# Projections of keys, queries and values moved between the batches of an attention, and part of the exponentials taken straight from PSUM

## The chip, the cores and the metric

One core of one Trainium2 chip runs the whole program. The metric is the device time of one execution in microseconds; of the kernel before there are three such times and one execution with a profile.

## What is computed

The input x has 16 batches of 100 rows and 256 columns, the context 16 batches of which the causal mask leaves the first 100 rows. There are 16 heads of 16 columns. The second part sends each row to 8 of 32 experts (4 of 8 groups are chosen first) and adds a shared expert.

```python
Q = layernorm(x) @ Wq + bq;  K = ctx @ Wk + bk;  V = ctx @ Wv + bv
scores = where(causal, Q K^T / sqrt(16), -inf)      # for each of 16 heads
x = x + softmax(scores) @ V @ Wo + bo
h = layernorm(x)
sc = sigmoid(h @ gate_w.T);  tki = top8(masked by groups(sc + gate_bias))
combine = 2.5 * normalised sc at tki
x = x + sum_e combine_e * (silu(h @ w_gate_e) * (h @ w_up_e)) @ w_down_e
      + (silu(h @ sh_gate.T) * (h @ sh_up.T)) @ sh_down.T
```

## The kernel before

Six queues are written out by hand, one block for each engine, with semaphores between them: SP (`sync`, all plain DMAs), POOL (`gpsimd`), ACT (`scalar`), DVE (`vector`), PE (`tensor`). Each engine works its list strictly in order; the order of a list is the only plan there is.

**Projections** (four groups of four batches, L792 to L842 on PE). For each group DVE takes the statistics (`group_stats`, L526 to L531), POOL the power -0.5 (L330), DVE normalises (L536), PE turns the rows (L811). Context, weights and turned rows are split in a high and a low part (ACT L390, L394, L412; POOL L332; DVE L542, L565) and each product is three matmuls of type f32r (`product`, L794, L800). Keys are stored twice, with the columns of even and of odd heads masked to zero (ACT L399, DVE L547), so that one matmul serves two heads; values get their bias on DVE (L555). All q, k and v stay in SBUF until the attention begins.

**Attention** (L844 to L950, one iteration for each batch i). PE: `turn(i,0)`, `turn(i,1)` (L875, transposes of the exponentials, four heads at a time), `scores(i+1)` (L849 the mask, L854 the products), `turn(i,2)`, `turn(i,3)`, `project(i-1)` (L918, waits for DVE's `ot`), `turn_rows(i-3)` (L928), `values(i)` (L901; L908 for the sums of the softmax). With `turn(i,0)` go the routing logits of batch i-4 (L861). DVE: the maximum of the scores (L579), four differences (L588, PSUM to SBUF), `residual(i-2)` with statistics (L597 to L605), `route` for a pair of batches in even iterations from 6 on (L630 to L660, some 20 instructions, each of which waits for the one before), the reciprocal of the sums and the scaled outputs (L614, L616), and in odd iterations from 7 on `positions_read` and `destinations` (L668 to L680), which writes a pair's list `dest` (L677). ACT: exponentials in place (L421), copies of turned tiles (L427), tanh of the logits (L444), the second norm (L432), turned rows (L437).

**Scatter.** POOL takes the power for batch B (L357) and then, for batch B-5, eight indirect DMAs (L362, "row stores"), each of which writes 100 rows of 1156 bytes to the experts' slots in DRAM. It waits for the pair's list (`dest_ready`) and, from batch 8 on, for the eight row buffers (XR). Route p, the list p and 16 row stores belong to the batches 2p and 2p+1.

**Behind the attention** PE works the shared expert (L965, L975) in eight parts between the last routings; then a table of tiles is made, and a loop over 132 tiles of 128 rows follows (L1025 on), with scatter-adds from POOL (L382), and the sum at the end. SP loads the experts' weights in six parts, at the end of the projections and behind each group of batches (L280 to L283).

```python
for B in range(NB):                      # POOL
    row_numbers(B)
    if B >= 5:
        rows_to_experts(B - 5)
```

## Time and profile before

| what | us |
|---|---|
| median of 3 runs (lowest, highest) | 660.82 (659.44, 664.47) |
| the profiled execution, its own time | 669.05 |
| its span, first to last instruction | 667.2 |
| first maximum of scores (DVE L579) | 49.90 |
| first row store (POOL L362) | 113.51 |
| last row store | 337.62 |
| first transpose of the tile loop (PE L1030) | 379.46 |

Over the span PE is busy 72%, DVE 52%, ACT 31%, POOL 56%. The page gives for each engine its busy time, then the span in 40 slices, the chain of waits that ended last, and groups of instructions by line: busy time and mean duration, and the idle time just before them with what ended it. A timeline row is start, duration, engine, line, operation, output <- inputs, count, and in brackets the idle time before it and what ended that; "remote" or "issue" stand where no instruction of the profile is seen to end it. PE's records come in pairs of a weight load (PEld) and a matmul; a plain f32 matmul is two records.

### The profile page before, as it was taken

The numbers are of one execution on the slowest core, as the hardware profiler recorded it, in microseconds if no ns is written. First come the engines' busy times: TensorE is split into PE (matmuls) and PEld (weight loads), VectorE is DVE, ScalarE is ACT, GpSimd is POOL, SyncE is SP. The second block draws the span as 40 slices with busy tenths as digits, with TensorE's granted clock in tenths as the row PEclk, the third lists the DMA queues.
The fourth block names the chain that finished last, engine by engine and source line by source line (L and its number), as shares of the span: only waits on it lengthen the run. The fifth ranks groups of instructions, "written<-read, shape, count | busy, mean of one in ns | idle before, by whom it ended". The sixth has DMA issues, their size and how long they took to land.

```text
span 667.2 us, 11613 instructions
## 1 busy us (share of the span) xinstructions
PE 482.2 (72%) x3088; PEld 358.4 (54%) x3089; DVE 344.0 (52%) x1022; ACT 206.0 (31%) x610; POOL 371.1 (56%) x324
## 2 busy tenths in 40 slices
PE   3997887595958663822046699999999999999402
PEld 3985565363636342411023387777777877787302
DVE  6857897455556552730011355555555655555216
ACT  3535562131314141100000054443443444354200
POOL 6640011727272727577720068888888888888800
PEclk9997995657576657876559899999999999999855
DMA  6258030352035303633437257778888888784055
GB/s 199 73 192 295 13 134 10 89 188 84 22 88 192 84 28 112 218 91 108 126 124 185 65 88 134 139 137 137 139 140 141 139 140 142 140 142 101 2 169 224
DMA packets 64792, 82.94 MB, mean 124 GB/s; under 512 B 14272, under 2 KB 53824, under 8 KB 64756
## 3 DMA queue, kind: packets, MB, share of 16 engines
q1 hardware_dynamic: 37556, 54.51, 27.2%
q0 software_dynamic: 27200, 27.98, 23.9%
q8 instruction: 19, 0.31, 0.2%
q14 instruction: 17, 0.14, 0.1%
HBM read 42.67 MB, written 43.93 MB: 130 GB/s over the span
## 4 chain that ended last, share of the span: by engine, by line
issue 26%; PE 25%; DMA 15%; DVE 11%; another core or an unknown queue 9%; POOL 8%; ACT 4%; POOLq 1%; SPq 1%; DVEq 0%; ACTq 0%
DMA sums<-ysb,tin 12%; POOL sums L382 7%; PE ps L875 4%; PE ps L800 3%; PE ps L965 3%; DMA fin<-sums 3%; PE ps L854 2%; PE ps L975 2%; PE ps L918 2%; PE ps L908 2%; PE ps L901 2%; PE ps L849 1%; DVE prob L588 1%; DVE rden L614 1%
## 5 line engine op out<-in xcount | busy, mean ns | idle before, releaser
L382 POOL DMA_INDIRECT sums<-ysb,tin x132 | 204.9, 1553 | 91.8 <-ACT ysb L501 55.7
L362 POOL DMA_INDIRECT slots<-xr,dest x128 | 127.3, 995 | 57.7 <-issue 36.8
L1039 PE MATMUL ps<-w_all,hts 128*128 x528 | 136.7, 381 | 8.6 <-issue 5.4
L1039 PEld LDWEIGHTS ps<-w_all,hts 128*128 128x128 f32 x528 | 99.0, 190 | 26.1 <-issue 12.8
L750 DVE COPY hts<-ps 128x256 f32<-128x256 f32 x132 | 55.9, 424 | 67.2 <-PE ps L1030 45.6
L501 ACT ACTIVATE ysb<-ps 128x256 f32<-128x256 f32 x132 | 50.7, 384 | 115.7 <-DMA sums<-ysb,tin 111.9
L1053 PE MATMUL ps<-w_all,ats 128*128 x264 | 84.7, 403 | 0.0
L357 POOL TENSOR_TENSOR rstd<-ve,cst 100x1 f32<-100x1 f32 x16 | 9.1, 567 | 95.1 <-DVE ve L605 95.1
L759 DVE SCALAR_TENSOR_TENSOR act_t<-opened_t,tin,ps 128x128 f32<-128x128 f32 x132 | 45.9, 348 | 21.0 <-DVE opened_t L754 13.9
L875 PE MATMUL ps<-cst,prob 100*100 100x100 f32 x256 | 42.3, 311 | 18.7 <-issue 13.4
L1030 PE MATMUL ps<-cst,tin 128*128 128x128 f32 x264 | 50.8, 275 | 2.6 <-issue 2.2
L754 DVE SCALAR_TENSOR_TENSOR opened_t<-opened_t,ps 128x128 f32<-128x128 f32 x132 | 37.3, 283 | 26.5 <-ACT opened_t L487 17.1
L875 PEld LDWEIGHTS ps<-cst,prob 100*100 100x100 f32 x256 | 30.9, 163 | 31.6 <-issue 20.6
L1030 PEld LDWEIGHTS ps<-cst,tin 128*128 128x128 f32 x264 | 36.0, 141 | 19.4 <-issue 7.6
L975 PE MATMUL ps<-sh_act,w_sh 128*128 128x400 f32 x32 | 16.9, 663 | 40.1 <-issue 28.0
L614 DVE RECIPROCAL rden<-ps 128x200 f32<-128x200 f32 x16 | 22.5, 1404 | 45.3 <-remote 45.3
L487 ACT ACTIVATE opened_t<-ps 128x128 f32<-128x128 f32 x132 | 36.2, 274 | 21.8 <-PE ps L1039 16.3
L1047 PE MATMUL ps<-cst,act_t 128*128 128x128 f32 x132 | 37.6, 285 | 6.1 <-DVE act_t L759 5.5
L1053 PEld LDWEIGHTS ps<-w_all,ats 128*128 128x128 f32 x264 | 39.5, 189 | 4.2 <-issue 0.4
L493 ACT ACTIVATE ats<-ps 128x128 f32<-128x128 f32 x132 | 37.0, 280 | 8.8 <-PE ps L1047 5.5
L579 DVE TENSOR_REDUCE nm<-ps 100x8 f32<-100x800 f32 x32 | 30.1, 983 | 18.5 <-PE ps L854 14.5
L918 PE MATMUL ps<-wo,ot 128*100 128x256 f32 x64 | 23.2, 499 | 19.5 <-DVE ot L616 19.5
(155 smaller groups left out, 698.6 us busy)
## 6 DMA issues: line engine op xcount, KB each, us to landing
tin<-slots SPq DMA_DIRECT2D x132, 144.5 KB
w_all<-w_exp SPq DMA_DIRECT2D x3, 2304.0 KB, 8.4
fin<-sums SPq DMA_DIRECT2D x12, 400.0 KB
slots<-pad SPq DMA_DIRECT2D x33, 144.5 KB, 2.2
sums<-pad SPq DMA_DIRECT2D x2, 1664.0 KB, 8.3
w_all<-w_exp SPq DMA_DIRECT2D x1, 2688.0 KB, 11.1
sums<-ysb,tin POOLq DMA_INDIRECT x132
slots<-xr,dest POOLq DMA_INDIRECT x128
```

What stands on the lines that cost most here:

```text
L362: pool.indirect_dma_start(slots[:], bass.IndirectOffsetOnAxis(ap=dest[:, B % XR, r:r + 1], axis=0), xr[:, B % XR, :], None).then_inc(rows_ ...
L382: pool.indirect_dma_start(sums[j % NSUM][:], bass.IndirectOffsetOnAxis(ap=tin[:, j % RING, ID:ID + 1].bitcast(U32), axis=0), ysb[:, j % YR ...
L493: a.activation(ats[:, s % 2, :], ps[:, 4 + s % 2, 0:P], ACT.Copy).then_inc(at_ready, 1)
L501: a.activation(ysb[:, s % YR, :], ps[:, 6 + s % 2, 0:D], ACT.Copy).then_inc(yt_ready, 1)
L750: v.tensor_copy(hts[:, s % 2], ps[:, s % 2, 0:KC * P].rearrange("p (k t) -> p k t", k=KC)).then_inc(lt_ready, 1)
L754: v.scalar_tensor_tensor(opened_t[:, 2 + s % 2, :], opened_t[:, s % 2, :], 1.0, ps[:, 2 + s % 2, 0:FI], ALU.add, ALU.mult).then_inc(opened, 1)
L759: v.scalar_tensor_tensor(act_t[:, s % 2, :], opened_t[:, 2 + s % 2, :], tin[:, s, bass.ds(e + WT, 1)], ps[:, 2 + s % 2, FI:2 * FI], ALU.mu ...
L875: last = t.transpose(ps[0:S, 4 + r % 2, j * S:(j + 1) * S], prob[:, B % 2, r, j * S:(j + 1) * S], ident[0:S, 0:S])
L1030: last = t.transpose(ps[:, s % 2, k * P:(k + 1) * P], tin[:, s, k * P:(k + 1) * P], ident)
L1039: last = t.matmul(ps[:, 2 + s % 2, 0:2 * FI].rearrange("p (t n) -> p t n", t=2), hts[:, s % 2, k, :], w[:, k], start=(k == 0), stop=(k == ...
L1047: t.transpose(ps[:, 4 + s % 2, 0:P], act_t[:, s % 2, :], ident).then_inc(at_psum, 1)
L1053: t.matmul(ps[:, 6 + s % 2, 0:D], ats[:, s % 2, :], w_all[:, bass.ds(e, 1), 2 * D:].rearrange("p o n -> p (o n)"), start=True, stop=True). ...
```

## The change

The projections become plain f32 (one product for three), and only pair 0 is projected ahead of the scores. Keys and queries of pair p+1 are made on PE in iteration 2p, behind `turn_rows`, values in iteration 2p+1; all of them are copied out of PSUM by ACT, which also masks both halves of the keys (one pair's q, k and v are held at a time). ACT also normalises x. The bias of the values goes through Wo into one row that POOL adds to x. The first four heads' differences go: ACT takes their exponentials from PSUM, one instruction per head with the scaled maximum as bias. Routing moves to odd iterations from 5 on, the list to even iterations from 6 on (`positions` on PE with `turn(i,1)`), the row stores to batch B-4 with 16 row buffers (XR) and their row numbers written at the start. 22 of 32 experts' weights are loaded at the start in two parts, the last 10 behind the last values. The tile loop is the same.

```diff
 ...
+            sp.dma_start(cb[:], col_bias).then_inc(bias_in, 16)
             rows_load(1)
-            sp.wait_ge(ctx_lo_ready, 1)
-            context_load(1)
+            rows_load(2)
+            rows_load(3)
+            sp.dma_start(rb_o[:], row_bias[1:2, :].to_broadcast([S, D])).then_inc(bias_in, 16)
+            sp.dma_start(bv[:], row_bias[0].rearrange("(k p) -> p k", p=P), allow_slow_non_contiguous=True).then_inc(bias_v_in, 16)
+            sp.dma_start(wo[:], w_attn[:, 3, :, :]).then_inc(weight_in[3], 16)
+            for g in range(1, NG):
+                context_load(g)
             sp.dma_start(wg[:], w_gate_t).then_inc(gate_in, 16)
             sp.dma_start(gb[:], gate_bias.rearrange("(o e) -> o e", o=1).to_broadcast([S, NE])).then_inc(gate_in, 16)
-            sp.dma_start(wo[:], w_attn[:, 3, :, :]).then_inc(weight_in[3], 16)
-            rows_load(2)
-            rows_load(3)
-            for g in range(2, NG):
-                sp.wait_ge(ctx_lo_ready, g)
-                context_load(g)
             sp.dma_start(w_sh[:], w_exp[0:2].rearrange("e p n -> p e n")).then_inc(shared_in, 16)
+            for first in range(0, EARLY, EARLY // 2):
+                experts_load(first, first + EARLY // 2)
 ...
+            sp.wait_ge(pv_psum, NB)
+            sp.wait_ge(score_psum, NB)
+            sp.wait_ge(v_psum, NP)
+            experts_load(EARLY, NE)
 ...
+            pool.wait_ge(bias_row_ready, 1)
+            biased(0)
+            biased(1)
+            for B in range(NB):
+                scale_of(B)
+                if B in (0, 1):
+                    biased(2 + B)
+                if B >= 4:
+                    rows_to_experts(B - 4)
+            for B in range(NB - 4, NB):
 ...
+            def normalised(p):
+                a.wait_ge(nmr_ready, p // 2 + 1)
+                if p >= XN // 2:
+                    a.wait_ge(xt_psum, p - XN // 2 + 1)
+                for B in (2 * p, 2 * p + 1):
+                    a.activation(xn[:, B % XN, :], x_all[:, B, :], ACT.Identity, bias=nmr[:, B:B + 1],
+                                 scale=rstd[:, B:B + 1]).then_inc(xn_ready, 1)
+
+            def xt_out(p, bank):
+                a.wait_ge(xt_psum, p + 1)
+                a.activation(h_all[:, :, p * PB:(p + 1) * PB], ps[:, bank, 0:KC * PB].rearrange("p (k t) -> p k t", k=KC),
+                             ACT.Copy).then_inc(xt_ready, 1)
 ...
+            def keys_out(p, bank):
+                a.wait_ge(k_psum, p + 1)
+                if p:
+                    a.wait_ge(score_psum, 2 * p)
                 for m in range(KC):
+                    for t in range(2):
+                        a.activation(k_s[:, m, t, :], ps[:, bank, m * PB:(m + 1) * PB], ACT.Identity, bias=bias_k[:, t, m:m + 1],
+                                     scale=parity[:, t:t + 1]).then_inc(k_ready, 1)
+            def queries_out(p, bank):
+                a.wait_ge(q_psum, p + 1)
                 for m in range(KC):
+                    a.activation(q_s[:, m, :], ps[:, bank, m * PB:(m + 1) * PB], ACT.Identity,
+                                 bias=cb[:, 0, m:m + 1]).then_inc(q_ready, 1)
+            def values_out(p, bank):
+                a.wait_ge(v_psum, p + 1)
+                if p:
+                    a.wait_ge(pv_psum, 2 * p)
+                a.activation(v_s[:].rearrange("p b (n a d) -> p (b n) a d", a=4, d=DH)[:, :, 0::3, :],
+                             ps[0:S, bank, :].rearrange("p (n t d) -> p n t d", t=2, d=DH), ACT.Copy).then_inc(v_ready, 1)
 ...
+            normalised(0)
+            a.wait_ge(bias_k_ready, 2)
+            keys_out(0, 5)
+            xt_out(0, 4)
+            values_out(0, 7)
+            queries_out(0, 6)
+            normalised(1)
+            xt_out(1, 4)
+            normalised(2)
+            xt_out(2, 5)
             def exps(B, r):
-                a.wait_ge(diff_ready, RG * B + r + 1)
-                a.activation(prob[:, B % 2, r, :], prob[:, B % 2, r, :], ACT.Exp, scale=DH ** -0.5).then_inc(prob_ready, 1)
+                if r:
+                    a.wait_ge(diff_ready, (RG - 1) * B + r)
+                    a.activation(prob[:, B % 2, r, :], prob[:, B % 2, r, :], ACT.Exp, scale=DH ** -0.5).then_inc(prob_ready, 1)
+                    return
+                a.wait_ge(exp_bias_ready, B + 1)
+                if B >= 2:
+                    a.wait_ge(pt_psum, RG * (B - 2) + 1)
+                for n in range(4):
+                    done = a.activation(prob[:, B % 2, 0, n * S:(n + 1) * S], ps[0:S, 0, n * S:(n + 1) * S], ACT.Exp,
+                                        bias=exp_bias[:, n:n + 1], scale=DH ** -0.5)
+                done.then_inc(prob_ready, 1)
 ...
+                p = i // 2
                 exps(i, 0)
                 exps(i, 1)
+                if i >= 2 and i % 2 == 0:
+                    values_out(p, 5)
                 if i >= 4:
                     a.wait_ge(pt_psum, RG * i + 1)
                     tanh_of_logits(i - 4, 4, TG)
 ...
                 exps(i, 2)
                 turned_out(i, 1)
                 exps(i, 3)
+                if i == 0:
+                    normalised(3)
+                    xt_out(3, 6)
+                    normalised(4)
+                    xt_out(4, 7)
                 turned_out(i, 2)
                 turned_out(i, 3)
+                if i < 3:
+                    normalised(5 + i)
                 if i >= 2:
                     second_norm(i - 2)
                 if i >= 3:
                     rows_turned(i - 3)
+                if i % 2 == 0 and p + 1 < NP:
+                    keys_out(p + 1, 4)
+                    queries_out(p + 1, 5)
+                if i in (1, 3, 5):
+                    xt_out(5 + i // 2, 4)
 ...
+            shift_group(0)
             v.wait_ge(bias_in, 32)
             v.wait_ge(parity_ready, 1)
-            v.tensor_scalar(bias_k[:, 0, :], cb_qk[:, 1, :], parity[:, 0:1], None, ALU.mult).then_inc(bias_k_ready, 1)
-            for g in range(NG):
-                projections(g)
+            for t in range(2):
+                v.tensor_scalar(bias_k[:, t, :], cb[:, 1, :], parity[:, t:t + 1], None, ALU.mult).then_inc(bias_k_ready, 1)
+            for g in range(1, NG):
+                group_stats(g)
+                shift_group(g)
+            v.memset(run[:], 0.0).then_inc(run_ready, 1)
 ...
+                    if i == 0:
+                        v.wait_ge(max_ready, 2 * B + 1)
+                        if B:
+                            v.wait_ge(prob_ready, RG * (B - 1) + 1)
+                        v.tensor_scalar(exp_bias[:], nm[:, 0:4], DH ** -0.5, None, ALU.mult).then_inc(exp_bias_ready, 1)
 
             def differences(B):
                 if B >= 2:
                     v.wait_ge(pt_psum, RG * (B - 1))
-                for r in range(RG):
+                for r in range(1, RG):
 ...
             for i in range(NB):
                 maximum(i)
                 differences(i)
+                if i == 0:
+                    row_of_biases()
                 if i >= 2:
                     residual(i - 2)
+                if i >= 5 and i % 2 == 1:
+                    route((i - 5) // 2)
                 if i >= 6 and i % 2 == 0:
-                    route(i // 2 - 3)
+                    v.wait_ge(pt_ready, RG * i + 2)
+                    positions_read((i - 6) // 2, 5)
+                    destinations((i - 6) // 2)
                 if i >= 2:
                     shift(i - 2)
                 if i >= 1:
-                    v.wait_ge(pv_psum, i)
-                    if i >= 7 and i % 2 == 1:
-                        positions_read((i - 7) // 2)
                     outputs_scaled(i - 1)
-                if i >= 7 and i % 2 == 1:
-                    destinations((i - 7) // 2)
 ...
+            def turn_input(p, bank):
+                t.wait_ge(xn_ready, 2 * p + 2)
                 for k in range(KC):
+                    for j in range(2):
+                        last = t.transpose(ps[:, bank, k * PB + j * S:k * PB + (j + 1) * S], xn[:, (2 * p + j) % XN, k * P:(k + 1) * P],
+                                           ident[0:S, 0:S])
                 last.then_inc(xt_psum, 1)
+            def keys(p, bank):
                 for m in range(KC):
+                    for k in range(KC):
+                        last = t.matmul(ps[:, bank, m * PB:(m + 1) * PB], wa[:, 1, k, m * P:(m + 1) * P], ctx[:, k, p * PB:(p + 1) * PB],
+                                        start=(k == 0), stop=(k == KC - 1), skip_group_check=True)
+                last.then_inc(k_psum, 1)
+            def queries(p, bank):
                 for m in range(KC):
+                    for k in range(KC):
+                        last = t.matmul(ps[:, bank, m * PB:(m + 1) * PB], wa[:, 0, k, m * P:(m + 1) * P], h_all[:, k, p * PB:(p + 1) * PB],
+                                        start=(k == 0), stop=(k == KC - 1), skip_group_check=True)
+                last.then_inc(q_psum, 1)
+            def values_projected(p, bank):
+                for j in range(2):
+                    for k in range(KC):
+                        last = t.matmul(ps[0:S, bank, j * D:(j + 1) * D], ctx[:, k, p * PB + j * S:p * PB + (j + 1) * S], wa[:, 2, k, :],
+                                        start=(k == 0), stop=(k == KC - 1), skip_group_check=True)
+                last.then_inc(v_psum, 1)
 ...
+                if r == 0:
+                    if e and p + 1 == NP:
+                        pass
+                    elif e:
+                        t.wait_ge(k_ready, 4 * (p + 2))
+                    else:
+                        t.wait_ge(xt_ready, 2 if p == 0 else min(5 + p, NP))
+                if r == 1:
+                    if e and p + 1 == NP:
+                        pass
+                    elif e:
+                        t.wait_ge(q_ready, KC * (p + 2))
+                    else:
+                        t.wait_ge(v_ready, p + 1)
+                        if p == 0:
+                            t.wait_ge(xt_ready, 3)
                 if r == 0 and B >= 4:
                     logits(B - 4, 4, TG)
                 if r == 2 and B >= 4:
                     t.wait_ge(tanh_ready, B - 3)
+                if r == 1 and e == 0 and p >= 3:
+                    positions(p - 3, 5).then_inc(pos_psum, 1)
+                if r == 3 and e == 0 and p >= 3:
+                    t.wait_ge(pos_ready, p - 2)
 ...
+            def iteration(p, e):
+                i = 2 * p + e
+                turn(p, e, 0)
+                turn(p, e, 1)
                 if i + 1 < NB:
-                    scores(i + 1)
-                turn(i, 2)
-                turn(i, 3)
+                    scores(p + e, 1 - e)
+                if i == 0:
+                    turn_input(3, 6)
+                    turn_input(4, 7)
+                    t.wait_ge(xt_ready, 5)
+                    t.wait_ge(weight_in[3], 16)
+                    t.wait_ge(bias_v_in, 16)
+                    for k in range(KC):
+                        last = t.matmul(ps[0:S, 7, 0:D], bv[:, k:k + 1].to_broadcast([P, S]), wo[:, k, :], start=(k == 0),
+                                        stop=(k == KC - 1), skip_group_check=True)
+                    last.then_inc(bias_psum, 1)
+                turn(p, e, 2)
+                turn(p, e, 3)
                 if i:
                     project(i - 1)
                 if i >= 3:
                     turn_rows(i - 3)
-                values(i)
+                if p + 1 == NP:
+                    pass
+                elif e == 0:
+                    t.wait_ge(pt_ready, RG * i + 3)
+                    keys(p + 1, 4)
+                    t.wait_ge(pt_ready, RG * i + 4)
+                    queries(p + 1, 5)
+                else:
+                    if p < 3:
+                        t.wait_ge(pt_ready, RG * i + 3)
+                        turn_input(5 + p, 4)
+                    t.wait_ge(pt_ready, RG * i + 4)
+                    values_projected(p + 1, 5)
+                values(p, e)
 ...
```

## Rows read from the trace of the kernel before

**Rows 1.** Stages: us; PE, PEld, DVE, ACT, POOL busy (count); PE clock; DMA share; GB/s.

```profile
0.00:49.90 49.90, 36.77 (x244) 35.04 (x245) 33.24 (x88) 20.88 (x30) 28.14 (x33) 1.00 0.49 154
5.00:10.00 5.00, 0.00 (x0) 0.00 (x0) 3.39 (x10) 2.36 (x4) 2.52 (x2) 1.00 0.88 304
113.20:147.50 34.30, 26.17 (x194) 16.89 (x193) 18.55 (x63) 8.98 (x23) 17.53 (x20) 0.60 0.42 136
276.50:338.00 61.50, 16.42 (x56) 8.78 (x54) 13.47 (x81) 2.24 (x6) 46.89 (x48) 0.61 0.37 104
338.00:379.50 41.50, 26.96 (x61) 13.04 (x62) 10.22 (x18) 2.02 (x4) 0.61 (x1) 0.79 0.48 137
```

**Rows 2.** Timeline around one train of row stores (start, duration, idle before).

```profile
113.51 1.22 POOL L362 DMA_INDIRECT slots<-xr,dest  x1 [3.34 <-DVE dest L677]
...
117.68 0.89 PE L901 MATMUL ps<-pt,v 100*32 100x100 f32 x32
...
122.83 0.36 PE L908 MATMUL ps<-pt,ones_pad 100*32 100x200 f32 x1 [0.35 <-issue]
...
125.89 0.22 DVE L660 SCALAR_TENSOR_TENSOR xr<-rt,wsum 100x64 f32<-100x64 f32 x1
...
133.84 0.99 POOL L362 DMA_INDIRECT slots<-xr,dest  x1 [0.30 <-issue]
...
136.52 1.41 DVE L614 RECIPROCAL rden<-ps 128x200 f32<-128x200 f32 x1 [10.33 <-remote]
...
136.56 0.20 ACT L444 ACTIVATE th<-ps 100x32 f32<-100x32 f32 x1 [17.49 <-remote]
...
147.84 1.04 POOL L362 DMA_INDIRECT slots<-xr,dest  x1 [3.94 <-DVE dest L677]
```

**Rows 3.** Stages as in rows 1: without stores, beneath stores, behind a release.

```profile
65.00:80.00 15.00, 12.37 (x198) 8.70 (x194) 13.37 (x27) 8.64 (x19) 1.30 (x4) 1.00 0.01 2
120.00:136.00 16.00, 8.92 (x35) 5.02 (x36) 4.79 (x33) 0.00 (x0) 11.76 (x14) 0.59 0.31 86
137.00:150.00 13.00, 12.76 (x101) 8.66 (x100) 9.01 (x22) 5.92 (x15) 2.43 (x3) 0.50 0.63 222
```

**Rows 4.** Timeline of POOL: first stores of three later trains.

```profile
182.05 1.04 POOL L362 DMA_INDIRECT slots<-xr,dest  x1 [3.94 <-DVE dest L677]
...
248.98 1.04 POOL L362 DMA_INDIRECT slots<-xr,dest  x1 [3.99 <-DVE dest L677]
...
276.78 1.04 POOL L362 DMA_INDIRECT slots<-xr,dest  x1 [2.53 <-DVE dest L677]
```

**Rows 5.** Timeline of PE: plain f32 products of 400 columns.

```profile
275.25 4.36 PE L965 MATMUL ps<-h_all,w_sh 128*128 128x400 f32 x8 [2.06 <-issue]
...
363.51 2.85 PE L965 MATMUL ps<-h_all,w_sh 128*128 128x400 f32 x8
```

**Rows 6.** Timeline: statistics of the first group of x.

```profile
5.30 1.40 DVE L526 BATCH_NORM_STATS2 st<-x_all 100x6 f32<-100x256 f32 x4 [5.18 <-DMA x_all<-x]
...
7.48 1.05 POOL L330 TENSOR_TENSOR rstd<-ve,cst 100x4 f32<-100x4 f32 x1 [2.94 <-DVE ve L531]
```

**Rows 7.** Timeline: ACT's exponentials of batches 0 and 6; PE behind the first routing.

```profile
52.31 1.01 ACT L421 ACTIVATE prob<-prob 100x400 f32<-100x400 f32 x2 [4.44 <-DVE prob L588]
...
95.54 1.02 ACT L421 ACTIVATE prob<-prob 100x400 f32<-100x400 f32 x2 [0.60 <-DVE prob L588]
...
104.68 2.03 PE L918 MATMUL ps<-wo,ot 128*100 128x256 f32 x4 [4.95 <-DVE ot L616]
```

**Rows 8.** Groups by line, ACT, up to 280 us: count, busy us, mean ns, idle.

```profile
L421 ACT ACTIVATE prob<-prob 100x400 f32<-100x400 f32 x64 | 33.2, 536 | 10.8 <-DVE prob L588 10.7
...
L399 ACT ACTIVATE k<-ps,bias_k,parity 128x400 f32<-128x400 f32 x8 | 5.5, 686 | 5.8 <-PE ps L800 4.1 <-DVE bias_k L569 1.7
...
L406 ACT ACTIVATE q<-ps,cb_qk 128x400 f32<-128x400 f32 x8 | 4.8, 595 | 5.9 <-PE ps L800 5.9
...
L444 ACT ACTIVATE th<-ps 100x32 f32<-100x32 f32 x14 | 2.7, 196 | 100.7 <-remote 81.8 <-PE ps L875 18.9
```

313 lines of the change are left out of this document (114 added, 199 removed).

## The prediction

> **What bounds the kernel now.** I read the table of stages first [rows 1]. The reader is to see that the projections take 49.9 us before the first maximum, the attention some 227 us up to the sixth list of destinations, the scatter of rows 61.5 us more, the rest of the shared expert 41.5 us, and that the experts' loop and the end behind them are not touched by the change. In the line from 113.2 to 147.5 ACT is busy 9 of 34 us and PE runs at 0.60 of its clock: no engine is full there, so something else sets the time.
>
> Then the order of instructions around one pair's list [rows 2]. POOL starts 16 row stores (L362) back to back at 113.51 us; the last starts at 133.84. PE issues the values of batch 7 (L901) at 117.68, the last ones (L908) at 122.83, but DVE, which waits for them at L614, goes on at 136.52 after 10.33 us idle, and ACT (L444) at 136.56 after 17.49 us. Only then the chain runs again: the next list is out when POOL starts its next train at 147.84, again after a wait for DVE's L677. The counts say the same [rows 3]: 13.2 matmuls per us (198 in 15 us) without row stores, 2.2 per us (35 in 16 us) beneath them, with ACT at zero. I call this the slow stretch: it opens about 4.5 us after a train's first store and lets go about 1.6 us after its last, and beneath it a matmul costs some 0.36 us (the 48 of one batch's values from 118 to 136). What causes it no view tells; I take it as it is.
>
> Trains start at 113.51, 147.84, 182.05, then (after one between) 248.98 and 276.78 [rows 2, 4]: periods of 34.3, 34.2 and twice 33.5 us, of which some 21 are the train and 23.3 pass from list to release. So 11 us lie between a release and the next list, and they are what the change can shorten or lengthen; the last three pairs follow without a gap until 338 us.
>
> **The change, part by part.** The sum is made in the profiled execution: 669.05 us, of which 667.2 are span; the median shown is 660.82, so 8.2 are taken off at the end.
>
> *The head.* Three matmuls on split operands become one plain f32 product, whose price L965 shows: 4 products of 400 columns (8 records) take 2.85 us at full clock, 4.36 with part of it at half [rows 5], 0.34 to 0.55 us a record. Only one pair of eight is projected before the scores; splits, low parts and the waits between ACT, POOL and DVE go. The scores of batch 0 are then not what is late. DVE is: it must take the statistics of all four groups before the first maximum. One group takes 2.2 us from its first L526 to POOL's L330, 1.05 there [rows 6], and the shift: 3.3 us. It starts the second group after both column bias and row bias have landed; ahead of these in SP's queue are now all four loads of x, 3.1 MB, an estimate of 16 to 17 us at the 154 GB/s to 304 GB/s that the first stretch and its best 5 us show [rows 1]. First maximum: 17 + 3 x 3.3 + 1 = 28 us instead of 49.9. Bounds: 20 us (loads early) and 35 us. I take 28.
>
> *Iterations without stores (batches 0 to 5).* Today they run from ACT's exponentials at 52.31 to those at 95.54 us, 7.2 us each [rows 7], with PE busy 12.4 of 15 us [rows 3], that is 6.2 us each. By rows 5 a pair adds 16 records of 200 columns (keys, queries; 2.7 us at full clock) and 8 of 256 (values; 1.7 us) to PE. ACT's copies with a pointer for the bias take 0.60 us per 400 columns, 0.69 with one for the scale, against 0.54 without [rows 8]; 0.2 of that is fixed (L444, 32 columns, 0.20 us), so 0.33 for 100 columns, 0.45 to 0.53 for 200. Four exponentials of 100 columns in place of one of 400: +0.8 us per batch. Keys out 4 x 0.53, queries out 2 x 0.43, values out 0.65: 3.6 us per pair. DVE gives up one difference (0.56 us) and half the keys; it was full, but is not the bound now. In an even iteration ACT goes exponentials 1.3 + 0.5, turned copies and waits to 7.3, then keys and queries out behind the last turn, 11.2 us in all, before the next exponentials; an odd one is PE's, 6.4 + 1.7 + waits, 8.8 us. So 20 us per pair against 14.4. Added to that: the third and fourth inputs' normalising between batch 0's copies (4.3 us), three more (2.3), and the first routing. That one sits in iteration 5 now, on DVE ahead of the reciprocal for which PE waits: today's shows the price, L918 idle 4.95 us [rows 7]; +3. First list, from the first exponentials at 29.5, three pairs, and 6 us into iteration 6: 29.5 + 60 + 4.3 + 2.3 + 3 + 6 = 105 us instead of 113.2. Bounds 95 (PE hides the copies) and 113 (clock at half).
>
> *The period of the four pairs that follow.* The list now comes in the middle of the even iteration i. Ahead of it nothing of keys, queries and values of i is issued: PE's projection of batch i-1 waits for DVE's scaled outputs, 2.5 us behind the list. So: projection to 3.5, rows turned to 3.9, keys 5.2; here the slow stretch opens. Eight records of queries and 48 of values at 0.36 us fill it; release at 23.3 (113.2 to 136.5 today), values done at 24. ACT's next exponentials stand behind queries out, so PE can't run ahead with the next turns and scores, as it does today (turns and scores of the next batches are issued within the slow stretch). Logits and first turn 1.6 us, then tanh: 26. And here the second loss: routing p+1 wants the tanh of its own iteration, where today it wants that of the one before and runs beneath the stores (its last, L660, at 125.89 [rows 2]; some 5.4 us hidden). Now it starts at 26, ends at 31.4; scaled outputs 33.4; projection, rows turned, projected values, values, logits, turn, positions, turn: 11.8 us at half clock, 7 at full; copy, positions read, list: 1.6. Next list at 42 to 47. PE ran at 0.50 for the 13 us behind a release though it was busy 12.8 of them [rows 3]; I take 44. By the Trainium skill (TensorE: Matmul & The Clock Gate, What's actually happening) activity releases the throttle, and PE's denser work here would run at full clock from the release: 41 us per pair, a total of 694; the row at 0.50 disagrees, and the sum doesn't use it. Against today's 34 the pair loses 10. Bounds: 35 (the train split, below) and 48. That the second eight stores follow without a gap needs the residual of batch i-1, which DVE reaches at 7.3 us and POOL needs at 10.6. Fifth list: 105 + 4 x 44 = 281 instead of 248.7.
>
> *The end.* Today the fifth list comes behind iteration 15, so only 27.8 us lie to the sixth. Now it comes in iteration 14; route, scaled outputs and all of iteration 15 with project, gate and up stand behind the release: 23.3 less what runs ahead, route to 26, outputs 28, project and values to 33.5, project again, rows, gate and up (4.4 at half clock), logits, positions, list: 43. Sixth list 324 instead of 276.5: +47.5. From there 48 stores and 41.5 us of PE's work as today; bounds -5 (less of the shared expert left) and +8 (a gap between the last pairs).
>
> *At nothing:* the row buffers' wait and iota on POOL (the first store of a train waits for DVE's list alone [rows 2, 4]); the expert weights loaded at the start, beneath the head and six batches; the last ten, some 4 MB behind batch 15, beneath 61 us of stores (some 14 to 20 us if that cover were gone); row bias through PE once (1 us in batch 0, inside the 4.3).
>
> Sum: 669.05 + 47.5 - 8.2 = 708 us. Its own range: first list 95 to 113, period 42 to 46 and the end's bounds give 687 to 732.
>
> **Rivals.** *The train splits.* If PE's projection of batch i-1 or the copy of turned rows (4.2 to 5 us) falls into the slow stretch, the residual waits for the release, POOL stores eight rows and pauses. Two stretches of some 8 us replace one of 19, routing moves into the second: period 35.5, fifth list 247, sixth 283: 667. For it: at half clock the copy comes at 5.0, just where the stretch opens. Against: today's rows just before it still come through on time.
>
> *The slow stretch doesn't come back, or half of it,* since what PE issues beneath the stores, and what lies in the DMA queues, is different. Then the trains bind: first list 105, then 22 us per pair (20.6 of stores), last store near 290 instead of 338: 613; with half of the loss per pair, 645. For it: the fifth train let go 14 us after its start, at 263, before its last store, and the earlier start of the stores then counts in full. Against: the first four trains held PE to their ends, with and without other DMA traffic.
>
> *The clock* stays at half beyond the release and the head's loads are late: 732, the upper end of the forecast's own range.
>
> **How the numbers follow.** My forecast 0.55; the split train 0.18, of which 0.11 ends within 1% and 0.07 above; no or half a slow stretch 0.27, faster. So faster 0.27, same 0.11, slower 0.62; 1% is about what these runs can tell (659.44 to 664.47). The range from 640 leaves out most of the full form of the faster case, and to 732 what lies above the forecast's range: some 0.2 together.
>
> **What would show it.** First maximum at 28 us; ACT's exponentials every 10 us in the first six batches; first L362-like store at 105; PE waiting for ACT's copy of the queries when a train ends; DVE's first routing instruction after the release, not beneath the stores; trains 44 us apart. Wrong if PE passes its values at its usual rate beneath the stores, if routing still runs there, or if trains come less than 36 us apart.

## The result and the profile after

The changed kernel takes 689.23 us (median of 10 runs, 686.18 to 694.88), the kernel before 663.66 us beside it (median of 10, 659.44 to 667.46): a ratio of 1.0392, 95% interval 1.0349 to 1.0435. The change makes the kernel slower by 3.9%. I had forecast 708 us. The profiled execution of the changed kernel took 696.52 us, span 694.7, more than its other runs; it is set against the profiled one of before (span 667.2, also above its median), a difference of 27.5 us where the medians differ by 25.6.

The stages of the changed kernel, with the columns of [rows 1]. The first three answer to the first stage, the stretch from 113.20 and the stretch from 276.50 there; the last two answer to the second and third stretch of [rows 3].

```profile
0.00:27.80 27.80, 12.60 (x55) 10.05 (x57) 9.04 (x48) 8.90 (x18) 5.28 (x15) 0.87 0.93 293
141.60:182.40 40.80, 29.18 (x220) 18.85 (x218) 17.89 (x63) 13.03 (x35) 17.06 (x18) 0.71 0.20 56
307.10:371.50 64.40, 27.18 (x80) 14.35 (x80) 18.94 (x95) 3.04 (x9) 47.33 (x49) 0.72 0.58 186
...
148.60:164.60 16.00, 10.21 (x53) 5.25 (x43) 0.00 (x0) 1.73 (x7) 11.51 (x12) 0.67 0.39 110
...
165.00:178.00 13.00, 8.72 (x42) 5.46 (x45) 10.46 (x42) 5.09 (x14) 0.57 (x1) 0.51 0.01 2
```

The reader sees the same picture as before, stretched: 40.80 us from list to list instead of 34.30, no engine full, and beneath the stores 53 matmuls in 16 us (3.3 per us) where [rows 3] have 35 (2.2 per us). The slow stretch is still there.

The timeline of the changed kernel, the head and then one pair from its train of stores to the next; it answers to [rows 2].

```profile
17.61 0.36 DVE L585 TENSOR_SCALAR bias_k<-cb,parity 128x2 f32<-128x2 f32 x2 [9.15 <-DMA rb_o<-row_bias]
...
27.77 0.97 DVE L597 TENSOR_REDUCE nm<-ps 100x8 f32<-100x800 f32 x1
...
101.38 1.22 POOL L352 DMA_INDIRECT slots<-xr,dest  x1 [6.27 <-DVE dest L700]
...
142.09 1.04 POOL L352 DMA_INDIRECT slots<-xr,dest  x1 [5.69 <-DVE dest L700]
...
146.39 1.52 PE L839 MATMUL ps<-h_all,wa 128*128 128x200 f32 x8
...
148.83 1.08 ACT L442 ACTIVATE prob<-ps,exp_bias 100x100 f32<-100x100 f32 x4
149.73 0.60 ACT L435 ACTIVATE prob<-prob 100x400 f32<-100x400 f32 x1
...
153.39 0.54 PE L938 MATMUL ps<-pt,ones_pad 100*32 100x200 f32 x4 [0.38 <-issue]
154.80 0.73 PE L872 MATMUL ps<-wg,h_all 128*100 128x32 f32 x4 [0.87 <-issue]
...
162.11 0.99 POOL L352 DMA_INDIRECT slots<-xr,dest  x1 [0.30 <-issue]
164.96 0.20 ACT L467 ACTIVATE th<-ps 100x32 f32<-100x32 f32 x1 [14.63 <-remote]
165.19 0.20 DVE L656 TENSOR_SCALAR rt<-th 100x64 f32<-100x64 f32 x1 [16.72 <-ACT th L467]
169.73 0.23 DVE L683 SCALAR_TENSOR_TENSOR xr<-rt,wsum 100x64 f32<-100x64 f32 x1
...
182.88 1.04 POOL L352 DMA_INDIRECT slots<-xr,dest  x1 [5.85 <-DVE dest L700]
...
264.74 1.04 POOL L352 DMA_INDIRECT slots<-xr,dest  x1 [5.88 <-DVE dest L700]
307.61 1.04 POOL L352 DMA_INDIRECT slots<-xr,dest  x1 [9.17 <-DVE dest L700]
```

VectorE stands 9.15 us for the row bias, so the first maximum comes at 27.77. Trains start at 101.38, 142.09, 182.88, (one more,) 264.74 and 307.61: four periods of 40.8 and one of 42.9. The release comes 22.9 us after the train's first store (tanh at 164.96), where [rows 2] have 23.0: that part has not grown. From the release to the next train 17.9 us pass; before it was 11.3 (136.52 to 147.84, [rows 2]). Routing, L656 to L683, now takes 165.19 to 169.96 within these, beneath nothing.

Where the 27.5 us come from, each from the two traces: the first train starts 12.1 us earlier (101.38 against 113.51), four periods of 40.8 instead of 33.9 lose 27.9, the step from the fifth train to the sixth (42.9 against 27.8) loses 15.1: the sixth train is 30.8 us late. The next pair's first store (331.21) leaves a gap of 2.6, the last store is 33.7 late (371.3 against 337.6). PE then has 7.7 us less left to do before its first instruction of the experts' loop (405.44 against 379.46, 26.0 late), and the loop and the end take 1.5 more.

### The profile page after: what moved, and what is told of

Same layout as the page of the kernel before. It is cut to its first block, busy times and chain, and to the rows that moved or that the text cites. A ratio compares the mean times of both kernels' runs of the same rounds, so it can differ in the third digit from the quotient of the medians.

```text
span 694.7 us, 11732 instructions
## 1 busy us (share of the span) xinstructions
PE 498.2 (72%) x3092; PEld 363.8 (52%) x3093; DVE 319.1 (46%) x982; ACT 229.5 (33%) x711; POOL 358.7 (52%) x316
## 4 chain that ended last, share of the span: by engine, by line
issue 24%; PE 24%; DMA 13%; another core or an unknown queue 12%; DVE 12%; ACT 6%; POOL 5%; SPq 1%; POOLq 1%; DVEq 0%; ACTq 0%
DMA sums<-ysb,tin 9%; POOL sums L376 5%; PE ps L1042 3%; PE ps L1116 3%; DMA fin<-sums 3%; PE ps L950 3%; PE ps L846 3%; DVE rden L637 2%; PE ps L1052 2%; DMA rb_o<-row_bias 2%; PE ps L1130 2%; ACT k_s L402 1%; PE ps L908 1%; PE ps L933 1%
## 5 line engine op out<-in xcount | busy, mean ns | idle before, releaser
L908 PE MATMUL ps<-cst,prob 100*100 100x100 f32 x256 | 40.2, 300 | 20.6 <-ACT prob L435 12.8
L950 PE MATMUL ps<-wo,ot 128*100 128x256 f32 x64 | 25.2, 533 | 33.6 <-DVE ot L639 33.5
L1107 PEld LDWEIGHTS ps<-cst,tin 128*128 128x128 f32 x264 | 36.2, 141 | 19.0 <-issue 7.0
L908 PEld LDWEIGHTS ps<-cst,prob 100*100 100x100 f32 x256 | 29.3, 156 | 31.7 <-ACT prob L435 17.4
L525 ACT ACTIVATE opened_t<-ps 128x128 f32<-128x128 f32 x132 | 36.2, 274 | 20.9 <-PE ps L1116 14.5
L656 DVE TENSOR_SCALAR rt<-th 100x64 f32<-100x64 f32 x8 | 1.7, 208 | 86.9 <-ACT th L467 71.0
L1042 PE MATMUL ps<-h_all,w_sh 128*128 128x400 f32 x64 | 32.2, 662 | 10.9 <-issue 10.9
## 6 DMA issues: line engine op xcount, KB each, us to landing
slots<-pad SPq DMA_DIRECT2D x33, 144.5 KB, 18.5
sums<-pad SPq DMA_DIRECT2D x2, 1664.0 KB, 11.8
```

What stands on the lines that cost most here:

```text
L908: last = t.transpose(ps[0:S, 4 + r % 2, j * S:(j + 1) * S], prob[:, e, r, j * S:(j + 1) * S], ident[0:S, 0:S])
L950: last = t.matmul(ps[0:S, 7, 0:D], ot[:, k, :], wo[:, k, :], start=(k == 0), stop=(k == KC - 1), skip_group_check=True)
L1042: last = t.matmul(ps[:, 4 * (n % 2) + part_of, 0:TG], w_sh[:, e, (2 * part_of + k) * P:(2 * part_of + k + 1) * P], h_all[:, k, group_cols( ...
L1107: last = t.transpose(ps[:, s % 2, k * P:(k + 1) * P], tin[:, s, k * P:(k + 1) * P], ident)
```

## The experiments

Ratios are to the kernel before, run beside it, with 95% intervals; a time without an interval is one profiled run.

### Routing behind the release

The kernel before, with one wait more (`b_route_late`):

```diff
                 if i >= 6 and i % 2 == 0:
+                    v.wait_ge(tanh_ready, i - 3)
                     route(i // 2 - 3)
```

> The kernel before with one more wait: from batch 6 on, the routing of a pair on VectorE also waits for the tanh of its own iteration, so that it can start only after the release and not beneath the row stores. Theory (what the change costs per pair is above all the routing that is no longer hidden, some 4.7 us of VectorE between the release and the list): the period of the trains goes from 34.2 to 38 to 40 us, the total up by 15 to 24 us (ratio 1.023 to 1.036), that is most of what the change itself costs. Rival (it is TensorE's added projections of keys, queries and values between release and list): the period stays at 34 to 35 us and the total moves by less than 5 us.

Measured: 677.92 us, ratio 1.0131 (1.0095 to 1.0167). POOL's first stores in its timeline:

```profile
113.15 1.22 POOL L362 DMA_INDIRECT slots<-xr,dest  x1 [3.33 <-DVE dest L677]
...
151.60 1.04 POOL L362 DMA_INDIRECT slots<-xr,dest  x1 [3.04 <-DVE dest L677]
...
183.77 1.04 POOL L362 DMA_INDIRECT slots<-xr,dest  x1 [3.28 <-DVE dest L677]
...
222.66 1.04 POOL L362 DMA_INDIRECT slots<-xr,dest  x1 [3.28 <-DVE dest L677]
...
261.38 1.04 POOL L362 DMA_INDIRECT slots<-xr,dest  x1 [3.29 <-DVE dest L677]
```

and ScalarE's tanh beneath the second of these trains:

```profile
165.97 0.20 ACT L444 ACTIVATE th<-ps 100x32 f32<-100x32 f32 x1 [11.09 <-remote]
```

Periods of 38.5, 38.9 and 38.7 are as the theory has them, 4.8 us more than the mean of 33.9 before. The second is 32.2: there the stretch let go while stores were still being issued (tanh at 165.97, 14.4 us after that train's first store), and nothing was lost. So the price of the step is shown. The total rose by 1.3% where 2.3 to 3.6% were expected: not every train holds the chain to its end. Why that train let go I can't tell.

The other way round, in the changed kernel: route and list one pair later (`a_route_lag`; POOL's and PE's order follow, the tail takes up the list that is left).

```diff
-                if i >= 5 and i % 2 == 1:
-                    route((i - 5) // 2)
-                if i >= 6 and i % 2 == 0:
+                if i >= 7 and i % 2 == 1:
+                    route((i - 7) // 2)
+                if i >= 8 and i % 2 == 0:
...
-                    positions_read((i - 6) // 2, 5)
-                    destinations((i - 6) // 2)
+                    positions_read((i - 8) // 2, 5)
+                    destinations((i - 8) // 2)
```

> The changed kernel with each pair's routing and list one pair of batches later, so that the routing on VectorE wants only tanhs that are already there when its train of stores begins, and can run beneath the stores. Theory (4.7 us of the longer period are the routing that now stands behind the release): between trains that hold TensorE to their end the period falls from 40.8 to 35.5 to 37 us. The first list then comes some 20 us later (121), so the total need not fall: 675 to 700 us. Rival (the period is longer because of TensorE's added projections alone): it stays at 40 to 41 us, and the total rises above 700 us.

Measured: 679.28 us, ratio 1.0200 (1.0109 to 1.0291). Its timeline, VectorE's routing between POOL's trains:

```profile
113.16 1.22 POOL L352 DMA_INDIRECT slots<-xr,dest  x1 [2.98 <-DVE dest L700]
...
119.43 0.18 DVE L656 TENSOR_SCALAR rt<-th 100x64 f32<-100x64 f32 x1
136.18 1.41 DVE L637 RECIPROCAL rden<-ps 128x200 f32<-128x200 f32 x1 [10.65 <-remote]
...
148.08 1.04 POOL L352 DMA_INDIRECT slots<-xr,dest  x1 [4.43 <-DVE dest L700]
...
183.53 1.04 POOL L352 DMA_INDIRECT slots<-xr,dest  x1 [3.62 <-DVE dest L700]
...
219.77 1.04 POOL L352 DMA_INDIRECT slots<-xr,dest  x1 [4.43 <-DVE dest L700]
```

Routing runs beneath the stores again, and the periods are 34.9, 35.4 and 36.2, 5.3 us below 40.8 in the mean. So of the 7.0 us that a period had grown (40.8 against 33.9), 5.3 are the routing. For PE's projections, all still there, 1.7 are left: the rival falls. Only the first list was expected later (121) than it came (113.16).

### The head

```diff
             sp.dma_start(cb[:], col_bias).then_inc(bias_in, 16)
+            sp.dma_start(rb_o[:], row_bias[1:2, :].to_broadcast([S, D])).then_inc(bias_in, 16)
             rows_load(1)
...
-            sp.dma_start(rb_o[:], row_bias[1:2, :].to_broadcast([S, D])).then_inc(bias_in, 16)
```

> The changed kernel with the load of the row bias ahead of the second, third and fourth load of x. Theory (VectorE stands 9 us for that bias, then takes the statistics of three groups, and the first maximum waits for these): the first maximum comes at 20 to 22.5 us instead of 27.8, the first list and all that follows come 5 to 7.5 us earlier, and the total falls from 689 to 682 to 684 us. Rival (TensorE's first projections, or the loads of x themselves, are late anyway): the first maximum moves by less than 2 us and the total by less than 3 us.

Measured: 686.43 us, ratio 1.0258 (1.0222 to 1.0293), 1.3% below the ratio of the changed kernel. VectorE in its timeline:

```profile
10.64 0.36 DVE L585 TENSOR_SCALAR bias_k<-cb,parity 128x2 f32<-128x2 f32 x2 [1.95 <-DMA rb_o<-row_bias]
...
23.11 0.97 DVE L597 TENSOR_REDUCE nm<-ps 100x8 f32<-100x800 f32 x1
```

The bias was on the path: the wait shrinks from 9.15 to 1.95 us, the first maximum moves from 27.77 to 23.11 and the first train from 101.38 to 97.05. It is some 4.5 us, a little less than expected; by the two ratios the total gains about 9 us, by the two medians 3.

### The second part of the change

Undone in `a_diffs`: four differences on VectorE and one exponential of 400 columns for each four heads.

```diff
...
-                for n in range(4):
-                    done = a.activation(prob[:, B % 2, 0, n * S:(n + 1) * S], ps[0:S, 0, n * S:(n + 1) * S], ACT.Exp,
-                                        bias=exp_bias[:, n:n + 1], scale=DH ** -0.5)
...
-                for r in range(1, RG):
+                for r in range(RG):
...
```

> The changed kernel with the second part of the change undone: four differences on VectorE and four exponentials of 400 columns, none straight from the scores. Theory (that part shortens the way from the first half of the maximum to the first turn by some 1.5 us a batch, and costs ScalarE only time that it has): without it the first list comes 4 to 9 us later, the period grows by up to 2 us, the total rises by 5 to 15 us over the 689 of the changed kernel. Rival (ScalarE's longer list of copies and exponentials is what lengthens the batches): without it the total falls by 3 to 10 us.

Measured: 689.50 us, ratio 1.0347 (1.0248 to 1.0446). Neither came: its trains start at 101.38, 141.62, 182.21, 222.91 and 263.73, all within about 1 us of the changed kernel's. In this kernel, whose batches wait for the stores, this part is worth nothing beyond the interval (1.0% either way); the loss belongs to the first part.

### The slow stretch

The prediction took it as given, as a TensorE that passes few matmuls (the expectations below say that it crawls). The fifth train of the kernel before (first store at 248.98, [rows 4]) shows that there is more to it. PE's last sums, VectorE that waits for them, and a stage between the two with the columns of [rows 1]:

```profile
253.19 1.20 PE L908 MATMUL ps<-pt,ones_pad 100*32 100x200 f32 x16
...
263.25 1.41 DVE L614 RECIPROCAL rden<-ps 128x200 f32<-128x200 f32 x1 [9.09 <-remote]
```

```profile
255.00:263.00 8.00, 0.00 (x0) 0.00 (x0) 0.00 (x0) 0.00 (x0) 6.25 (x9) 0.78 0.29 80
```

Here PE has passed the batch's values without a gap by 254.4 and then has nothing to do, and VectorE, which waits for nothing but these values, goes on 8.9 us later. In [rows 2] the last sum ends at 123.2, 13.3 us ahead of VectorE; in the iterations between two trains it is 0.2 us (144.84 to 145.05). ScalarE's tanh follows its logits by 9.4 to 10.7 us in the first three trains of both kernels. So by the records PE's results reach the engines that wait for them late, and this, not the rate of the matmuls, is what holds the chain; the low rate is a second sign of the same stretch, and this train shows the one without the other. What keeps the results back no view shows.

What the stretch hangs on decides what either kernel can reach, so POOL was held back in the kernel before. With one store in flight (`b_gate1`), and with two or four (`b_fly2`, `b_fly4`: one semaphore for each place in flight):

```diff
                 for r in range(TOPK):
+                    if r >= 1:
+                        pool.wait_ge(rows_out[B % XR], 16 * (TOPK * (B // XR) + r - 0))
```

```diff
+                    s = B * TOPK + r
+                    if s >= FLY:
+                        pool.wait_ge(rows_out[s % FLY], 16 * (s // FLY))
...
-                                            xr[:, B % XR, :], None).then_inc(rows_out[B % XR], 16)
+                                            xr[:, B % XR, :], None).then_inc(rows_out[s % FLY], 16)
```

> The kernel before with POOL waiting, ahead of each row store but a batch's first, until the store before it has landed: one store in flight instead of many. Theory A (TensorE crawls because finished stores pile up behind one another): the train takes longer than 21 us, but matmuls beneath it pass at 5 per us or more instead of 2.2, VectorE's wait of 10 us for the values is below 3 us, and the total falls below 640 us. Theory B (TensorE crawls as long as row stores are being issued at all): the stretch grows with the train, the period goes from 34 to 45 us or more, and the total rises above 700 us.

> As the kernel with one store in flight, but with two. Theory A: if a store lands less than 2.6 us after its issue, nothing is held back, and trains of 21 us, a period of 34 us and a total within 1% of the kernel before are seen; otherwise the crawl weakens and the total falls. Theory B: the total rises by as much as the trains get longer, from 0 to 30 us.

> The kernel before with at most four row stores in flight. If the crawl sets in when more than a few stores are open (in the kernel before it opens some 4.5 us, or three to four stores, after the first), four are enough to bring part of it back: period 30 to 34 us, matmuls beneath the stores at 2 to 6 per us, total 645 to 670 us. If it needs a longer queue: stores every 1.3 to 1.6 us, VectorE held only by POOL's square roots behind the stores (5 us as with two in flight), period 26 to 30 us, total 625 to 645 us.

Measured: 824.5, 665.13 and 672.7 us (before beside them: 668.22 for the first two, 664.43 for the third). The timeline of the kernel with one in flight:

```profile
113.97 1.22 POOL L364 DMA_INDIRECT slots<-xr,dest  x1 [3.33 <-DVE dest L679]
117.25 1.01 POOL L364 DMA_INDIRECT slots<-xr,dest  x1 [2.06 <-DMA slots<-xr,dest]
...
119.01 0.86 PE L910 MATMUL ps<-pt,ones_pad 100*32 100x200 f32 x16
119.80 0.54 PE L863 MATMUL ps<-wg,h_all 128*100 128x32 f32 x4
...
141.78 0.16 DVE L611 SCALAR_TENSOR_TENSOR nmr<-mv,rstd 100x1 f32<-100x1 f32 x1 [15.85 <-POOL rstd L357]
```

PE passes the 16 sums of the softmax in 0.86 us; in [rows 2] the last of them starts at 122.83, 5.2 us after the first of that batch's values. ScalarE's tanh comes 0.4 us behind the logits. So PE is free, as theory A says, and the total went as theory B says, for a reason that neither had: stores are now 3.1 us apart, and the square root of the next batch stands behind eight of them in POOL's list, so VectorE waits 15.85 us for POOL. With two in flight that wait is still 5.09 and 6.97 us in the first pair, and the last 48 stores take 87.5 us instead of 60.8; its 665.13 us lie within the 661.68 to 670.22 of before beside it, so one run shows no gain. With four the wait on landed stores held POOL at three stores out of 128, and VectorE's waits for values are back (9.54, 4.75, 9.68 and 9.65 us): with four the slow stretch is there as without a limit.

In the changed kernel VectorE needs a square root less often behind a train, so the same was tried there, with two and three in flight.

> As the changed kernel with three in flight, but with two, as in the kernel before where TensorE ran at its usual rate. Theory: no slow stretch either, stores every 1.55 to 1.9 us, the last one near 300 to 345 us, total 630 to 665 us. Rival (what slows TensorE in the changed kernel is something else than the stores in flight, for instance its denser work): the period stays above 37 us, the total above 680 us.

> The changed kernel with at most three row stores in flight: POOL waits ahead of each store for the one three before it. Theory (TensorE crawls when POOL issues stores faster than they land; it ran at its usual rate beneath the stores in the kernel before with one or two in flight): no slow stretch, the attention's pairs run on beneath the stores, POOL's stores become the bound at 1.3 to 1.6 us each, the last one near 270 to 305 us instead of 371, and the total is 600 to 640 us. Rival (three in flight are already enough for the crawl): the period stays above 37 us and the total within 2% of 689 us.

Measured: two in flight 638.13 us, ratio 0.9594 (0.9514 to 0.9673), its last store ends at 340.8 instead of 372.3; three in flight 678.08 us, ratio 1.0182 (1.0080 to 1.0284). POOL in the timeline of the kernel with three, all waits for a list or a landed store from 100 to 240 us:

```profile
103.05 1.22 POOL L356 DMA_INDIRECT slots<-xr,dest  x1 [6.41 <-DVE dest L704]
...
121.98 0.99 POOL L356 DMA_INDIRECT slots<-xr,dest  x1 [1.57 <-DMA slots<-xr,dest]
...
138.46 1.04 POOL L356 DMA_INDIRECT slots<-xr,dest  x1 [4.44 <-DVE dest L704]
...
149.21 0.99 POOL L356 DMA_INDIRECT slots<-xr,dest  x1 [1.93 <-DMA slots<-xr,dest]
...
168.05 1.04 POOL L356 DMA_INDIRECT slots<-xr,dest  x1 [5.55 <-DVE dest L704]
...
208.75 1.04 POOL L356 DMA_INDIRECT slots<-xr,dest  x1 [5.69 <-DVE dest L704]
...
220.15 0.99 POOL L356 DMA_INDIRECT slots<-xr,dest  x1 [2.57 <-DMA slots<-xr,dest]
237.91 1.04 POOL L356 DMA_INDIRECT slots<-xr,dest  x1 [5.24 <-DVE dest L704]
```

This settles more than either expectation asked. The train from 168.05 has no pause and takes 40.7 us to the next; those from 138.46 and 208.75 have one pause each in their middle and take 29.6 and 29.2; the first, with its pause near the end, 35.4. In the two with a pause in the middle the results are in time from then on (tanh at 150.43 and 220.17, 0.7 and 0.4 us behind its logits), although eight stores follow 0.30 us behind one another. So it may not be the number in flight but the lack of a pause. That was tried without any wait for landing:

```diff
                 for r in range(TOPK):
+                    pool.memset(idle[:], 0.0).then_inc(idle_done, 1)
+                    pool.wait_ge(idle_done, B * TOPK + r + 1)
```

> The changed kernel with a POOL memset of its own (128x289, 0.34 us in the changed kernel's profile, and POOL waits for its end) ahead of each row store, and no wait for any store to land: stores 1.7 to 1.9 us apart instead of 1.3. Theory P (TensorE crawls because POOL issues stores without a pause): no slow stretch, period 28 to 31 us, total 635 to 660 us, as with two in flight. Theory Q (it takes the wait for landed stores, so what counts is how many are open): the slow stretch stays, now beneath trains of 28 us, period above 40 us, total above 690 us.

Measured: 624.19 us in one run, with 662.61 to 672.26 for the seven of before beside it. POOL and PE in its timeline:

```profile
122.28 0.99 POOL L356 DMA_INDIRECT slots<-xr,dest  x1 [0.30 <-POOL idle L354]
123.27 0.36 POOL L354 MEMSET idle<- 128x289 f32 x1
123.93 0.99 POOL L356 DMA_INDIRECT slots<-xr,dest  x1 [0.30 <-POOL idle L354]
...
124.30 0.89 PE L937 MATMUL ps<-pt,v_s 100*32 100x100 f32 x32
125.01 0.86 PE L942 MATMUL ps<-pt,ones_pad 100*32 100x200 f32 x16
```

Stores are 1.65 us apart instead of 1.30, and PE passes the 48 matmuls of a batch's values in 1.6 us beneath them; ScalarE's tanh follows its logits by 0.4 to 1.2 us in the first five trains. Periods are 27.7 to 31.0 us, and the time is 11 us below what Theory P had. The slow stretch is gone with no wait for a landed store, as Theory P says, and both forecasts of Theory Q failed. What it is in the pause stays open. With one in flight a store starts 3.1 us after the one before (`b_gate1`), so with 1.65 us between starts I estimate that no more than two are open at a time, as in the kernels with two in flight: that fewer are open is not ruled out by this run. Against it stand the trains of `a_fly3`, whose stores come 1.30 us apart again behind their one pause; against the gap alone stand the 0.9 us between the halves of a train in the kernel before, which end nothing. The last store ends at 327.8 instead of 372.3. The kernel before with the same memset (`b_pause`):

> The kernel before with the same POOL memset ahead of each row store. Theory (without the slow stretch both kernels are bound by POOL's stores and by what stands between two lists, and the change then gains, since its first list comes 12 us earlier and its POOL needs nothing from VectorE between a train's two halves that isn't there): trains of 28 us, period 30 to 32 us because VectorE waits for square roots that stand behind eight stores each, last store near 340 to 350 us, total 636 to 652 us, above the 624 of the changed kernel with the same memset. Rival (the change gains nothing even then): total 628 us or less.

Measured: 643.16 us, ratio 0.9668 (0.9579 to 0.9757), lists 30.8 us apart. Its table of waits says why:

```profile
DVE nmr L613 <- POOL rstd L359: 61.4, 15, 8.3
```

VectorE waits 61.4 us in all for square roots (6.8 in the kernel before), 58 of them in the ten waits behind stores. So with the slow stretch gone the change gains: 624 against 643, some 19 us, of which one side is a single run. In the traces the first train is 10.3 us earlier and the last store 18.5.

A last one adds to the changed kernel with two in flight the early bias and the last batch's square root ahead of the sixth list's stores (`a_fly2_more`).

> The changed kernel with two row stores in flight, the row bias loaded ahead of the later loads of x, and POOL taking the last batch's square root ahead of the sixth list's stores (VectorE waited 20 us for it there). Theory: first list 4.5 us earlier, the last store 5 to 10 us earlier, total 628 to 634 us, against 638 with two in flight alone. Rival: the load of the last experts holds the stores of that time anyway, and the total moves by 4.5 us at most.

Measured: 639.56 us, ratio 0.9588 (0.9498 to 0.9679): no gain over 638. The rival holds, in POOL's timeline at the load of the last experts:

```profile
245.69 0.99 POOL L356 DMA_INDIRECT slots<-xr,dest  x1 [0.30 <-issue]
253.67 0.99 POOL L356 DMA_INDIRECT slots<-xr,dest  x1 [6.98 <-DMA slots<-xr,dest]
...
259.70 0.99 POOL L356 DMA_INDIRECT slots<-xr,dest  x1 [3.76 <-DMA slots<-xr,dest]
```

The first train came at 97.0 and VectorE's wait of 20.28 us for that square root shrank to 0.66, but a store that must wait for another to land waits for the 3.8 MB of expert weights too (the DMA engines are busy 98% and more from 247 to 256 us), and the last store was no earlier. The memset has no such wait; the shortest time of all, 624, is that of the changed kernel with the memset.

## Why the prediction was right, and where it was off

*Direction and mechanism: right.* The forecast was slower, because routing moves from beneath the stores to behind the release and the fifth list moves ahead of iteration 15. Both are seen: L656 starts 0.2 us behind the tanh of its own iteration, and 5.3 us per period come back when that is undone. The slow stretch stayed (3.3 matmuls per us beneath the stores instead of 2.2), and it ends as long after a train's first store as before (22.9 us, 23.0 in [rows 2]). The size was off: +27.5 us instead of +47.5.

*First maximum: right, for the reason given.* 28 forecast, 27.8 measured, the row bias at 17.6 and three groups of statistics behind it; with the bias early it moves by 4.7.

*First list: 3.6 us too late.* 105 forecast, 101.4 measured. From the first exponentials (28.99) the sum had 75.6 us, the trace has 72.4: six iterations took 64.4 us where the terms gave 69.6, and the way into the seventh took 8.0 where 6 were given, so one error hid part of the other.

*The period: 44 forecast, 40.8 measured; this is the step that was off.* Of its two losses the first doesn't exist. "ACT's next exponentials stand behind queries out, so PE can't run ahead with the next turns and scores": PE makes the queries from 146.39 on without a gap, and its first gap comes only at 149.5, 7.4 us after the train's first store, where the sum had the slow stretch from about 5 us on. ACT has the queries out at 149.0 and both exponentials at 150.3, and PE ends the values 11.8 us after the first store, not 24; PE turns and scores the next batch beneath the stores as it did before, and the tanh comes with the release, 22.9 us after the train's first store instead of the forecast 26. I had placed the copies in the order of the list but not in time: queries out took 0.76 us and needed nothing that was slow. The price beneath it was misread too: the 48 matmuls of one batch's values do not take from 118 to 136, the last of them starts at 122.83 in the row itself ([rows 2]), and what lasts to 136.52 is VectorE's wait for results that are there. The second loss, routing, was put at 5.4 us and measured 4.8 in place, 5.3 by undoing it. The four periods are 12.6 us of the 20 that the forecast was over, the first list 3.6.

*The end.* Fifth to sixth list: 43 forecast, 42.9 measured, and on the way PE ends the last batch's values at 33.4 us, forecast 33.5. That these 15.1 us more than before come from the steps of the last batch is argued from this order; no run takes that part back alone. From there the prediction had "as today", with bounds of -5 and +8: the gap came (2.6 us), and 7.7 us less of PE's work was left behind the last store, more than the lower bound had. With 1.5 us more in the loop that is the rest of the 20: 12.6 + 3.6 - 2.6 + 7.7 - 1.5 = 19.8. Two figures of the forecast do not follow from its own terms: they give 685 for the lower end of its range, not 687, and 281 for the last store without a slow stretch (105 + 8 x 22), not 290.

*The clock: right.* 13 us behind the release the granted clock was 0.51 (0.50 before, [rows 3]), the lower of its two levels. The rule of the Trainium skill that I had weighed (TensorE: Matmul & The Clock Gate, What's actually happening) would have given 41 us per period by a full clock there; 40.8 came, but at the low level, so the agreement is no support for it. Nor was PE's work there denser: it was busy 8.7 of the 13 us, against 12.8 before.

*At nothing:* the last experts' load cost nothing beneath stores that wait for no landing; where they do, single stores stood 6.98 and 3.76 us for it.

*Rivals.* The train didn't split by itself. What was held against a vanishing stretch was read a little too strongly: not four but three trains of the kernel before held VectorE to their ends, in the fourth it went on at 233.00, ahead of the last store (235.92). That the stretch goes away I had given 0.27 with 613 to 645 us; with pauses the changed kernel lands there, at 624 and 638, but the change alone doesn't bring it.

## What to carry to other kernels

Before a step is moved, look at what it waits for and what covers it now: routing that waits for a result of its own iteration lost a cover worth 5.3 us in each of four periods, more than the 12.1 us that the shorter head gave. When other engines stand still beneath a train of indirect DMAs, put a pause between them and look again; here 0.35 us of memset per store took 65 us off the changed kernel (689 to 624, one run) and 22 off the one before (665 to 643), and it turned the sign of the change. Then ask what stands behind the paced stores in the same list. And before a wait is put down to a slow engine, look when that engine had finished what was waited for.

## What I had not expected of the hardware

While POOL issues row stores 0.30 us behind one another, TensorE passes 2.2 to 3.3 matmuls per us, and what it has finished reaches ScalarE and VectorE some 9 to 13 us late; when 0.66 us lie between the stores, it passes the 48 of a batch's values in 1.6 us and ScalarE goes on within 1.2 us. In two trains one pause of 1.9 and 2.6 us in the middle ended the slow stretch for the rest of it. In the kernel before some 0.9 us without a store, between the two halves of a train, do not. What passes between the engines no run shows. The Trainium skill (NOTIFIC — the notification-queue block, 7.1 Overflow) says that the path for an engine's records can hold back the engine that makes them; whether the recording has a part in the slow stretch was not tried, and no run here can show it.
